# An adjacency stream with five slots in SBUF instead of four

## The edit

`RAW` goes from 4 to 5, 8 KB more of each partition. The ring is turned by one: chunk 0 goes to slot 4, which turned x doesn't use, and chunk n to slot (n + 4) mod 5. Chunk 0 therefore waits for nothing, and chunks 1 to 4 wait for 2, 4, 6 and 8 groups of `xt_lo`, where chunks 0 to 3 did. From chunk 5 on, each waits for the release of the chunk five places before it, instead of four. A parameter of the compilation, `dynamic_dma_scratch_size=1024`, is added. All other lines of the diff put `slot_of(n)` in place of `n % RAW`.

```diff
@@ -32,7 +32,7 @@
     HALF = DN
     N = RT * P
     OWN = (0, 1, DT, DT + 1)
-    RAW, AT = 4, 3
+    RAW, AT = 5, 3
     PT = 4
     assert DT == RT // 2 and 2 * GRAPH == P
     SCALE = float(F) ** -0.5
...
@@ -368,6 +368,10 @@
         SCORE_BANK = (7, 5, 6, 7, 7, 5, 6, 7)
         U_BANK, O_BANK, CONST_BANK, PT_BANK = 0, 1, 5, (6, 7, 2, 3)
 
+        def slot_of(n):
+
+            return (n + RAW - 1) % RAW
+
         def load_wait(n):
 
             before = n - RAW
...
@@ -383,7 +387,7 @@
             return own_ready, STREAM[before][2] + 1
 
         def loaded(n):
-            return raw_loaded[n % RAW], 16 * (n // RAW + 1)
+            return raw_loaded[slot_of(n)], 16 * (n // RAW + 1)
 
         def counts_degree(g):
 
...
@@ -409,10 +413,10 @@
                 for n, (kind, r, g) in enumerate(STREAM):
                     if n >= RAW:
                         sp.wait_ge(*load_wait(n))
-                    else:
-
-                        sp.wait_ge(xt_lo_ready, GROUPS // RAW * (n + 1))
-                    slot = raw[:, n % RAW]
+                    elif n:
+
+                        sp.wait_ge(xt_lo_ready, 2 * n)
+                    slot = raw[:, slot_of(n)]
                     if n == X_AT:
                         for group in LARGE:
                             sp.dma_start(xk[:, GT * group:GT * (group + 1), :], x[group]).then_inc(x_loaded, 16)
...
@@ -425,14 +429,14 @@
                         for e in range(QT):
                             sp.dma_start(sc[:, e, half], adj_own[e, :, half]).then_inc(inside_loaded, 16)
                     if kind == "own" and g > DG:
-                        sp.dma_start(slot[:, :, 0:QW], adj_t[r, g, :, :, 0:QW]).then_inc(raw_loaded[n % RAW], 16)
+                        sp.dma_start(slot[:, :, 0:QW], adj_t[r, g, :, :, 0:QW]).then_inc(raw_loaded[slot_of(n)], 16)
                     elif kind == "degree" and g == DG:
-                        sp.dma_start(slot[:, 0:QT, :], adj_t[r, g, :, 0:QT, :]).then_inc(raw_loaded[n % RAW], 16)
+                        sp.dma_start(slot[:, 0:QT, :], adj_t[r, g, :, 0:QT, :]).then_inc(raw_loaded[slot_of(n)], 16)
                     elif kind != "natural":
-                        sp.dma_start(slot, adj_t[r, g]).then_inc(raw_loaded[n % RAW], 16)
+                        sp.dma_start(slot, adj_t[r, g]).then_inc(raw_loaded[slot_of(n)], 16)
                     else:
                         sp.dma_start(slot.rearrange("p t w -> p (t w)"),
-                                     adj_own[r, :, g * HALF:(g + 1) * HALF]).then_inc(raw_loaded[n % RAW], 16)
+                                     adj_own[r, :, g * HALF:(g + 1) * HALF]).then_inc(raw_loaded[slot_of(n)], 16)
                 sp.wait_ge(fin_ready, QT)
                 sp.dma_start(out[0:QT].rearrange("t p f -> p t f"), fin[:, 0:QT, :]).then_inc(stored, 16)
                 sp.wait_ge(fin_ready, 2 * QT)
...
@@ -443,9 +447,9 @@
                 for k in range(GROUPS * GROUPS):
                     if k >= RAW:
                         sp.wait_ge(at_ready, k - RAW + 1)
-                    else:
-                        sp.wait_ge(xt_lo_ready, GROUPS // RAW * (k + 1))
-                    sp.dma_start(raw[:, k % RAW], adj_t[k // GROUPS, k % GROUPS]).then_inc(raw_loaded[k % RAW], 16)
+                    elif k:
+                        sp.wait_ge(xt_lo_ready, 2 * k)
+                    sp.dma_start(raw[:, slot_of(k)], adj_t[k // GROUPS, k % GROUPS]).then_inc(raw_loaded[slot_of(k)], 16)
 
                 sp.wait_ge(at_ready, GROUPS * GROUPS)
                 for g in range(GROUPS):
...
@@ -1129,7 +1133,7 @@
                     dve.wait_ge(at_used, k - AT + 1)
                     dve.wait_ge(counted, counted_through(PRODUCTS[k - AT]))
                 dve.wait_ge(*loaded(n))
-                ts(at[:, k % AT], raw[:, n % RAW], 0.0, None, ALU.not_equal).then_inc(at_ready, 1)
+                ts(at[:, k % AT], raw[:, slot_of(n)], 0.0, None, ALU.not_equal).then_inc(at_ready, 1)
 
             xt_lo(0)
             xt_lo(1)
...
@@ -1545,7 +1549,7 @@
                       x_t=x[order].reshape(groups, chunk, F // P, P).transpose(0, 3, 2, 1), adj_t=adj_t,
                       adj_own=a[mine].reshape(2 * own // P, P, N), node=order[None, :], **shared)
         in_maps.append({f"in_{name}": np.ascontiguousarray(v) for name, v in arrays.items()})
-    nc = bacc.Bacc("TRN2", target_bir_lowering=False, num_devices=CORES)
+    nc = bacc.Bacc("TRN2", target_bir_lowering=False, num_devices=CORES, dynamic_dma_scratch_size=1024)
     args = [nc.dram_tensor(name, v.shape, mybir.dt.from_np(v.dtype), kind="ExternalInput").ap() for name, v in in_maps[0].items()]
     out = nc.dram_tensor("out", (2 * own // P, P, F), mybir.dt.float32, kind="ExternalOutput").ap()
     gnn_then_graph_attention(nc, *args, out)
```

More of the change, by code:

```diff
@@ L537, in mask_own @@
                     u, n = i - QT, STREAM.index(("natural", i, 1))
-                    item = raw[:, n % RAW].rearrange("p t w -> p (t w)")
+                    item = raw[:, slot_of(n)].rearrange("p t w -> p (t w)")
                     pool.wait_ge(*loaded(n))
@@ L954, in count_degrees @@
                     else:
-                        edges = raw[:, n % RAW]
+                        edges = raw[:, slot_of(n)]
                         act.wait_ge(degree_edges, DEGREES.index(n) + 1)
@@ L1168, in degrees @@
                 def degrees(n, kind, r, g):
-                    item = raw[:, n % RAW]
+                    item = raw[:, slot_of(n)]
                     dve.wait_ge(*loaded(n))
```

## The program it belongs to

```python
def _L0_gnn_ref(input_features, adj, W, b):
    A = (adj != 0).astype(input_features.dtype)
    hidden = input_features @ W + b
    deg = jnp.sum(A, axis=0)
    return A @ hidden / deg[:, None]

def _L1_gnn_ref(x, b, edge_encoding, ptr, Wq, bq, Wk, bk, Wv, bv):
    n = x.shape[0]
    graph_id = jnp.searchsorted(ptr, jnp.arange(n), side='right') - 1
    mask = graph_id[:, None] == graph_id[None, :]
    query, key, value = x @ Wq.T + bq, x @ Wk.T + bk, x @ Wv.T + bv
    a = jnp.where(mask, query @ key.T * scale, 0.0)
    scores = (a + b + edge_encoding) * jnp.where(mask, 1.0, -1000000.0)
    softmax = jax.nn.softmax(scores, axis=-1) * mask
    return softmax @ value

x = _layernorm(x + _L0_gnn_ref(x, adj, W0, b0), axis=-1)
x = _layernorm(x + _L1_gnn_ref(x, adj, adj, ptr, Wq, bq, Wk, bk, Wv, bv), axis=-1)
```

## Baseline

| | us |
|---|---|
| median of 3 executions | 269.34 (268.79 to 269.82) |
| the profiled execution, its own time | 269.27 |
| span of the profiled execution, slowest core | 267.5 |
| spans of the 8 cores | 260.0 to 267.5 |

### Profiler output for the unedited kernel

How to read it: one execution, slowest core, us unless ns; L and a number is a source line. 1 busy time by engine, 2 the same in 40 slices (tenths; PEclk the granted TensorE clock), 3 DMA queues, 4 the chain that set the end, 5 groups by cost and what they waited for, 6 DMA issues and landing times.

```text
span 267.5 us, 4665 instructions; the slowest of 8 cores (260.0 to 267.5 us)
## 1 busy us (share of the span) xinstructions
PE 233.0 (87%) x1814; PEld 227.4 (85%) x1814; DVE 162.0 (61%) x287; ACT 147.1 (55%) x375; POOL 51.3 (19%) x58
## 2 busy tenths in 40 slices
PE   7999998999999998799179999997793994979980
PEld 7899998999999997799189999996793994969970
DVE  2488953335533633333358887558675983998954
ACT  3366459505799644487876169161731669357710
POOL 1089993000000000000003300003005300371011
PEclk9999999999999999999759999999999899899997
DMA  4998999999999999999999999999889549950001
GB/s 133 298 331 218 315 337 331 336 332 325 326 272 319 342 319 311 332 328 339 321 315 313 327 320 303 257 339 338 304 240 353 190 108 233 315 208 0 4 26 62
DMA packets 14878, 71.67 MB, mean 268 GB/s; under 512 B 1922, under 2 KB 5250, under 8 KB 7810
## 3 DMA queue, kind: packets, MB, share of 16 engines
q1 hardware_dynamic: 14850, 71.31, 83.3%
HBM read 70.78 MB, written 0.52 MB: 267 GB/s over the span
## 4 chain that ended last, share of the span: by engine, by line
DMA 46%; PE 26%; DVE 17%; ACT 4%; SPq 3%; issue 2%; POOL 1%; DVEq 0%; POOLq 0%; ACTq 0%
DMA raw<-in_adj_t 43%; PE ps L638 13%; PE ps L582 8%; DVE at L1132 3%; DMA raw<-in_x_t 3%; DVE least L1193 2%; PE ps L589 2%; ACT counted_edges L962 2%; PE ps L654 1%; DVE xk L1230 1%; DVE own_at L1176 1%; PE ps L733 1%; DVE xk L1210 1%; DVE raw L1181 1%; SPq L418 1%
## 5 line engine op out<-in xcount | busy, mean ns | idle before, releaser
L638 PE MATMUL ps<-hid,at 128*128 128x256 f32 x1024 | 128.2, 287 | 14.0 <-DVE at L1132 13.8
L638 PEld LDWEIGHTS ps<-hid,at 128*128 128x128 f32 x1024 | 126.3, 196 | 15.3 <-issue 8.5
L1132 DVE TENSOR_SCALAR at<-raw 128x2048 fp32r<-128x2048 f32 x32 | 40.4, 1261 | 47.3 <-DMA raw<-in_adj_t 42.3
L962 ACT ACTIVATE counted_edges<-raw 128x512 uint8<-128x512 f32 x66 | 40.8, 620 | 34.7 <-DVE raw L1181 34.6
L962 ACT ACTIVATE counted_edges<-at 128x512 uint8<-128x512 f32 x72 | 44.5, 621 | 18.7 <-DVE at L1132 17.8
L524 POOL TENSOR_TENSOR rstd<-xmean,consts 128x4 f32<-128x4 f32 (+1 forms) x5 | 3.7, 731 | 169.9 <-DVE xmean L1216 169.9
L487 POOL TENSOR_TENSOR hid<-hsum,hid 128x512 fp32r<-128x512 f32 x16 | 27.7, 1767 | 12.7 <-ACT hid L930 12.7
L1181 DVE TENSOR_SCALAR raw<-raw 128x2048 f32<-128x2048 f32 (+1 forms) x17 | 20.3, 1194 | 11.3 <-DMA raw<-in_adj_t 11.2
L654 PE MATMUL ps<-hid,own_at 128*128 128x256 f32 x128 | 17.7, 300 | 4.2 <-DVE own_at L1176 4.2
L654 PEld LDWEIGHTS ps<-hid,own_at 128*128 128x128 f32 x128 | 17.1, 208 | 4.4 <-DVE own_at L1176 4.4
L733 PE MATMUL ps<-pT_hi,kn 128*128 128x256 f32 x64 | 14.1, 307 | 3.7 <-DVE pT_lo L1251 3.7
(11 more groups left out here) (178 smaller groups left out, 309.7 us busy)
## 6 DMA issues: line engine op xcount, KB each, us to landing
raw<-in_adj_t SPq DMA_DIRECT2D x49, 1024.0 KB, 11.2
raw<-in_adj_own SPq DMA_DIRECT2D x6, 1024.0 KB, 12.6
raw<-in_x_t SPq DMA_DIRECT2D x8, 512.0 KB, 10.0
raw<-in_adj_t SPq DMA_DIRECT2D x6, 512.0 KB, 8.6
xk<-in_x SPq DMA_DIRECT2D x4, 512.0 KB, 9.8
sc<-in_adj_own SPq DMA_DIRECT2D x4, 512.0 KB, 10.5
out<-y SPq DMA_DIRECT2D x2, 256.0 KB, 2.8
w_in<-in_W SPq DMA_DIRECT2D x1, 256.0 KB, 3.3
```

The lines of the kernel that those rows point to most:

```text
L638: last = nc.tensor.matmul(ps[:, bank + t // 2, (t % 2) * F:(t % 2 + 1) * F], at[:, k % AT, q, t * P:(t + 1) * P], hid[:, GT * g + q, half ...
L962: last = nc.scalar.activation(counted_edges[:, q, :], edges[:, q, :], ACT.Copy, accum_out=degp[:, GT * g + q, r:r + 1])
L1132: ts(at[:, k % AT], raw[:, n % RAW], 0.0, None, ALU.not_equal).then_inc(at_ready, 1)
```

## On the chip

The edit saved 1.5% of the run time.

The changed kernel took 265.5 us (median of 4 executions, 265.37 to 265.58) beside 269.58 us of the kernel before (4 executions, 268.79 to 270.62): ratio 0.9846, 95% interval 0.9811 to 0.9881. The forecast was 265.2 us.

The account below looks back on a forecast made before the run. The prediction took the adjacency stream over DMA to set the pace where the change acts. Its terms summed as 2.6 + 1.5 = 4.1 us, so 269.3 - 4.1 = 265.2 us, range 262.3 to 268.2.

Parts of the forecast that it names:

- The first term: Between 20 and 30 us, 334 instead of 246 GB/s: 0.88 MB moved ahead by earlier issue, worth 2.6 us.
- The second term: Between 212 and 220 us, a fifth slot lets one more MB flow: at most 3.1 us, half counted, 1.5 us.
- Waits of TensorE: The lead from 20 to 30 us should shorten TensorE's 13.8 us of waits for the stream.
- the middle: Up to about 188 us DMA stays full, so the earlier lead should survive; no gain of its own counted.
- The strongest way to the other side: Queued megabyte delays x rows and small late loads, traffic slows VectorE and ScalarE, tail later: 271 us; slower given 0.05.

## Review

### Why the forecast time was right and one of its two terms wrong

Here "four deep" means that SyncE issues no chunk before the release of the chunk four places ahead of it in the stream, as with four slots, and "five deep" the same with five, as the fifth slot allows. Of the stream's 61 chunks, counted from 0, 48, 49, 52 and 53 are own rows, 54 to 56 the last degrees, and 50, 51 and 57 to 60 natural rows.

The main cause of the measured gain is the deeper queue that the fifth slot allows, and not the earlier start. With the fifth slot in use but the first chunks started as before, the kernel took 264.34 us against 268.37 us (ratio 0.9832, 0.9762 to 0.9902), as much as the whole change gives within the intervals (265.5 against 269.58 us, ratio 0.9846, 0.9811 to 0.9881). With the earlier start and no chunk let more than four deep it took 268.57 us, ratio 1.000 (0.9961 to 1.0039). The larger part comes where the stream changes from products to own rows, natural rows (those for the softmax outside the graph) and the last degrees, behind about 190 us: with five deep only from chunk 49 on the ratio was 0.9896 (0.9809 to 0.9983), with five deep only until chunk 47 it was 0.998 (0.9949 to 1.001).

**The first term, 2.6 us from transfers moved ahead between 20 and 30 us: wrong, it is nothing that can be measured.** The prediction read 246 GB/s in that stretch beside 334 GB/s behind it, and took the difference for lack of queued work. Three readings would have warned. First, the share of busy DMA engines there was 0.92, so they were not out of work. Second, the first two chunks had been issued at 16.5 and 18.8 us on that core, the slowest, before the low stretch, and chunk 0 was held up at most in part by its wait for turned x, since SyncE was busy until 15.6 us issuing the short columns bq and bk; the change issues it at 16.6 to 18.0 us, no sooner. Third, the rate of that stretch differs from core to core with the same program. Here are the stretches 20 to 30 us and 50 to 188 us of core 5, before and then after:

```profile
core 5: us, PE busy (x) PEld busy (x) DVE busy (x) ACT busy (x) POOL busy (x), PEclk, DMA share, GB/s
50.00:188.00 138.00, 129.82 (x1015) 127.80 (x1014) 74.17 (x121) 83.27 (x257) 6.31 (x6) 0.95 0.99 328
20.00:30.00 10.00, 9.65 (x80) 9.43 (x79) 9.04 (x10) 6.95 (x11) 9.75 (x7) 1.00 0.95 318
```

```profile
core 5: us, PE busy (x) PEld busy (x) DVE busy (x) ACT busy (x) POOL busy (x), PEclk, DMA share, GB/s
50.00:188.00 138.00, 129.78 (x1030) 127.52 (x1029) 76.00 (x123) 82.37 (x251) 6.30 (x6) 0.98 0.99 334
20.00:30.00 10.00, 9.65 (x80) 9.42 (x79) 8.43 (x10) 6.92 (x11) 10.00 (x7) 1.00 0.89 266
```

This core moved 318 GB/s from 20 to 30 us before, and 266 after. The prediction had taken the lowest of eight: the mean over the cores, by packets begun, is 282 GB/s before and 276 after. The first transfer of x rows is issued 6 us sooner (near 19.3 instead of 25.2 us) and lands no sooner (32.6 instead of 32.3 us); 14.14 MB had come in by 50 us before and 14.09 MB after.

In the stretch from 20 to 30 us lie some 600 packets of 4 bytes. The Trainium skill ("DMA: Bandwidth & Descriptors", Rules for kernel authors) says that a last dimension that isn't contiguous becomes one descriptor for each element; the trace agrees: two columns of 256 words (bq and bk) are issued from 10.7 to 15.6 us, and 577 to 666 such packets lie between 13 and 25 us on every core, where 12 us from 50 us on hold about 62. Whether they cause the low rate wasn't tried.

**The second term, 1.5 us from one more MB between 212 and 220 us: right in place, too small, and for a reason told too simply.** With five deep only from chunk 49 on, the ratio of 0.9896 is a gain of 2.8 us. On the mean of the eight cores the stretch from TensorE's last product with the stream to VectorE's last reduction of natural rows fell from 49.3 to 45.2 us, 4.1 us, of the 5.7 us by which the mean span of the profiled executions fell; the slowest core gained 3.9 us. With only the depth changed the stretch took 45.4 us, with only the earlier start 49.2 us. The prediction halved an upper limit of 3.1 us, which was the transfer of one chunk, because TensorE was busy from 212 to 220 us. But what a slot changes is not only when a byte moves in that hole: from 212 to 220 us 0.8 MB more did flow, on the mean of the eight cores (1.22 MB before, 1.98 MB after), yet none on the slowest (0.61 and 0.64 MB). Before, chunk 54 could not be issued until ScalarE had finished an exponential four chunks back, at 211.5 us; with five slots it waits for own rows instead and goes out at 199.7 us, 12 us sooner. The waits of SyncE's queue for exponentials were taken for the cost, yet their total on the slowest core grew from 10.2 to 13.1 us (on the mean of the eight from 10.9 to 11.9 us) while the kernel became faster: what counts is which chunk stands behind it and what is already in SBUF by then.

**Waits of TensorE.** The prediction's 2.6 us were to come out of TensorE's waits for the stream's products, 13.8 us on the slowest core. They did not: on the mean of the eight cores these waits took 9.7 us before and 10.1 us after. What became shorter is the wait for own rows. Before, five of eight cores waited 4.2 us for them, after, one; the wait for the low parts of the probabilities `pT_lo`, 0.6 to 4.1 us before, fell to 0.6 us on six cores and 1.3 us at most. Part of this was handed on to a wait of 1.6 to 4.4 us, on seven cores, for rows that VectorE normalises. The last product ends 0.9 us sooner, not 2.6.

**The clock, a share of the gain that no run separates.** Before and then after, core 1, in stretches of 4 us:

```profile
core 1: us, PE busy (x) PEld busy (x) DVE busy (x) ACT busy (x) POOL busy (x), PEclk, DMA share, GB/s
...
200.00:204.00 4.00, 0.78 (x3) 0.78 (x4) 3.09 (x4) 0.20 (x1) 2.34 (x1) 0.66 0.96 265
204.00:208.00 4.00, 4.00 (x21) 4.00 (x20) 3.96 (x8) 0.91 (x1) 0.00 (x0) 0.50 0.90 274
...
220.00:224.00 4.00, 0.64 (x7) 0.40 (x4) 2.05 (x6) 4.00 (x12) 0.00 (x0) 1.00 0.97 216
224.00:228.00 4.00, 4.00 (x24) 4.00 (x25) 3.15 (x10) 2.37 (x4) 0.00 (x0) 0.65 0.99 289
```

```profile
core 1: us, PE busy (x) PEld busy (x) DVE busy (x) ACT busy (x) POOL busy (x), PEclk, DMA share, GB/s
...
204.00:208.00 4.00, 0.46 (x4) 0.25 (x3) 4.00 (x2) 1.05 (x1) 3.99 (x2) 1.00 1.00 364
208.00:212.00 4.00, 3.14 (x17) 3.14 (x18) 3.97 (x7) 1.96 (x3) 0.01 (x1) 0.67 0.33 121
...
220.00:224.00 4.00, 3.91 (x35) 3.67 (x34) 2.90 (x8) 3.46 (x11) 0.00 (x0) 1.00 0.93 281
224.00:228.00 4.00, 3.66 (x32) 3.42 (x30) 3.83 (x14) 4.00 (x11) 0.19 (x1) 1.00 1.00 401
```

Before, TensorE's granted clock was 0.50 from 204 to 208 us (1.2 instead of 2.4 GHz) behind 0.78 us of work in the 4 us ahead, and 0.65 from 224 to 228 us behind another wait. After, it was 0.67 from 208 to 212 us. On the mean of the cores the records show 8.5 us at half clock behind 190 us before, and 2.1 us after, the last record of each core left out. The Trainium skill ("TensorE: Matmul & The Clock Gate", What's actually happening) says that the lower clock is the default state and that activity releases it; the trace agrees, the low clocks shown here follow stretches in which TensorE worked for 0.78, 0.64 and 0.46 of 4 us. No run separates this share from that of the waits themselves: with only the depth changed, the gain was whole and 5.1 us at half clock remained.

**What the middle adds.** With five slots the stream was 1.1 MB ahead at 188 us. Used only there, the fifth slot gave a ratio of 0.998. Used late alone it gave 0.9896, against 0.9846 and 0.9832 with both; these intervals overlap. But the times are those of the slowest core. The mean of the eight cores' spans was 262.3 us in 19 executions of the kernel before (261.6 to 264.0 us), 262.5 us in nine with only the earlier start, 261.0 us in ten with five deep only until chunk 47 (260.4 to 262.2 us), 260.5 us in three with five deep only from chunk 49 on, and 258.5 us in four with only the depth changed (257.8 to 258.8 us), all on one chip. So the middle alone shortens the mean core by 1.3 us, the late part alone by 1.8 us, and both by 3.8 us; of the middle's share the slowest core keeps little (its span was 265.9 instead of 266.6 us on the mean of the executions). The prediction put this middle at nothing, since it took DMA to be full there.

**The strongest way to the other side** was a longer queue that delays the x rows and slows VectorE and ScalarE. The delay came, but nothing followed from it: the last of the four large transfers of x rows landed at 39.3 instead of 38.1 us, and on the mean of the eight cores VectorE was busy for 162.7 us after and 163.0 us before, ScalarE for 147.2 and 147.1 us.

So the forecast of 265.2 us met 265.5 us with 2.6 us from a place that gave none, 1.5 us for one that gave 2.8 us alone, and nothing for the middle. That the sum was right is luck: errors of opposite sign hid each other.

Left open is how the gain divides behind 190 us. With four deep again from chunk 48 to 54 the kernel took 266.77 against 269.51 us, and with four deep again from 54 on 266.69 us; both hold chunk 54 back, and each keeps about 2.8 us. Own rows in time are not enough alone, since in the second of these no core waited over 1.1 us for them.

### What to carry to other kernels

A deeper ring pays where the kind of work in its slots changes, so that a slot is held by a slow user (here an exponential) and the next transfer stands behind it; look up for each late transfer which release it waits for, and what it would wait for with one slot more. A low rate beside a busy share of 0.9 or more is no sign that an earlier issue would help: count the bytes that had come in, and look at all cores, before a gap is counted as a gain. When a forecast is a sum, each term needs its own test, as a right total can be two wrong terms. And where only the slowest of several cores is timed, look at the mean of their spans too: it can show a part of the gain that the slowest core hides.

### What was not expected of the hardware

A busy share of 0.99 is not the most that DMA can move. From 50 to 188 us all cores showed a share of 0.98 to 1.00 before and 0.99 to 1.00 after, and yet 324.5 GB/s on the mean before and 332.6 after; the mean 8 KB packet took 396 ns before and 386 ns after. The other kernels give 325.4 and 326.0 GB/s with four deep in this stretch, 333.4 and 334.0 with five deep throughout it. Two that are five deep until chunk 47 and four deep behind it, so for the last 3 us of this stretch, give 328.3 and 328.1 at a share of 0.97. The mean 8 KB packet took 391 to 396 ns in the three kernels that are four deep here and 383 to 386 ns in the five others, so with one more chunk in the queue the packets were shorter by 1 to 3%; by which mechanism, no run shows.
